# Group statistics of a two-layer convolution: one operand in PSUM or as a scalar

## The edit

In `local_var` the deviations of the means go to PSUM (`spread`, in the bank of `pst`) and are copied back to SBUF, so that the square has one operand in PSUM and one in SBUF; the sums with the variances are written to PSUM too. In `scales` the two products rs * rs * vare become one tensor_scalar with two scalar operands, whose result lies in PSUM (`spot`), as does that of the next instruction; the scale is a tensor_scalar with rs as its scalar; the offset takes the mean from `pst` instead of from its copy in SBUF.

```diff
--- before.py
+++ after.py
@@ -403,11 +403,10 @@
     taps_hi = [sb(f"taps_hi{i}", [H, OC, PITCH], F16) for i in range(2)]
     taps_lo = [sb(f"taps_lo{i}", [H, OC, PITCH], F16) for i in range(2)]
     bnp = sb("bnp", [H, GC * SUBS, 6])
-    columns = sb("columns", [H, 13])
-    names = ("msum", "vsum", "gm", "vare", "sd", "rs", "s1", "s2", "s3")
-    col = {n: columns[:, i:i + 1] for i, n in enumerate(names)}
-    scale = [columns[:, 9 + i:10 + i] for i in range(2)]
-    offset = [columns[:, 11 + i:12 + i] for i in range(2)]
+    columns = sb("columns", [H, 10])
+    col = {n: columns[:, i:i + 1] for i, n in enumerate(("msum", "vsum", "gm", "vare", "sd", "rs"))}
+    scale = [columns[:, 6 + i:7 + i] for i in range(2)]
+    offset = [columns[:, 8 + i:9 + i] for i in range(2)]
 
     def psum(name, shape):
         return ctx.enter_context(nc.psum_tensor(name, shape, F32))
@@ -417,6 +416,8 @@
     p1 = [psum(f"p1_{i}", [H, BC, TR]) for i in range(2)]
     pw = psum("pw", [H, BANK])
     pst = psum("pst", [H, BANK])
+    spot = {n: pst[:, 2 + i:3 + i] for i, n in enumerate(("s2", "s3"))}
+    spread = pst[:, 8:8 + 2 * GC * SUBS].rearrange("p (n s) -> p n s", s=2)
 
     raw_loaded = [sem(f"raw_loaded{i}") for i in range(2)]
     full_loaded = sem("full_loaded")
@@ -779,23 +780,25 @@
 
 
         def local_var(v):
-            base = 3 * v.group
+            base = 4 * v.group
             need(dve, mean_ready, v.group + 1)
             need(dve, scales_ready, v.group)
             dve.tensor_copy(col["gm"][:], pst[:, 0:1]).then_inc(mean_chain, 1)
             need(dve, mean_chain, base + 1)
             means = bnp[:, :, 1:6:3]
-            dve.tensor_scalar(means, means, col["gm"][:, 0:1], None, ALU.subtract).then_inc(mean_chain, 1)
+            dve.tensor_scalar(spread, means, col["gm"][:, 0:1], None, ALU.subtract).then_inc(mean_chain, 1)
             need(dve, mean_chain, base + 2)
-            dve.tensor_tensor(means, means, means, ALU.mult).then_inc(mean_chain, 1)
+            dve.tensor_copy(means, spread).then_inc(mean_chain, 1)
             need(dve, mean_chain, base + 3)
-            dve.scalar_tensor_tensor(means, bnp[:, :, 2:6:3], 2.0 / BANK, means, ALU.mult, ALU.add).then_inc(var_sum, 1)
+            dve.tensor_tensor(spread, spread, means, ALU.mult).then_inc(mean_chain, 1)
+            need(dve, mean_chain, base + 4)
+            dve.scalar_tensor_tensor(spread, bnp[:, :, 2:6:3], 2.0 / BANK, spread, ALU.mult, ALU.add).then_inc(var_sum, 1)
             need(dve, var_sum, v.group + 1)
-            dve.tensor_reduce(col["vsum"][:], means, AX.XY, ALU.add).then_inc(var_local, 1)
+            dve.tensor_reduce(col["vsum"][:], spread, AX.XY, ALU.add).then_inc(var_local, 1)
 
 
         def scales(v, part):
-            base = 5 * v.group
+            base = 4 * v.group
             if part == 0:
                 need(dve, var_ready, v.group + 1)
                 dve.tensor_scalar(col["vare"][:], pst[:, 1:2], EPS, None, ALU.add).then_inc(vare_ready, 1)
@@ -804,16 +807,15 @@
             need(dve, sd_ready, v.group + 1)
             dve.reciprocal(col["rs"][:], col["sd"][:]).then_inc(scale_chain, 1)
             need(dve, scale_chain, base + 1)
-            dve.tensor_tensor(col["s1"][:], col["rs"][:], col["rs"][:], ALU.mult).then_inc(scale_chain, 1)
+            dve.tensor_scalar(spot["s2"], col["rs"][:], col["rs"][:, 0:1], col["vare"][:, 0:1], ALU.mult,
+                              ALU.mult).then_inc(scale_chain, 1)
             need(dve, scale_chain, base + 2)
-            dve.tensor_tensor(col["s2"][:], col["s1"][:], col["vare"][:], ALU.mult).then_inc(scale_chain, 1)
+            dve.tensor_scalar(spot["s3"], spot["s2"], -0.5 * SX, 1.5 * SX, ALU.mult, ALU.add).then_inc(scale_chain, 1)
             need(dve, scale_chain, base + 3)
-            dve.tensor_scalar(col["s3"][:], col["s2"][:], -0.5 * SX, 1.5 * SX, ALU.mult, ALU.add).then_inc(scale_chain, 1)
+            need(dve, norm_done, FILLS * GC * (v.group - 1))
+            dve.tensor_scalar(scale[v.gslot][:], spot["s3"], col["rs"][:, 0:1], None, ALU.mult).then_inc(scale_chain, 1)
             need(dve, scale_chain, base + 4)
-            need(dve, norm_done, FILLS * GC * (v.group - 1))
-            dve.tensor_tensor(scale[v.gslot][:], col["rs"][:], col["s3"][:], ALU.mult).then_inc(scale_chain, 1)
-            need(dve, scale_chain, base + 5)
-            dve.scalar_tensor_tensor(offset[v.gslot][:], col["gm"][:], -1.0, scale[v.gslot][:], ALU.mult,
+            dve.scalar_tensor_tensor(offset[v.gslot][:], pst[:, 0:1], -1.0, scale[v.gslot][:], ALU.mult,
                                      ALU.mult).then_inc(scales_ready, 1)
 
 
```

## The program it belongs to

```python
def _gn(v, G=32, eps=1e-5):                 # group norm, 3 channels in a group
    g = v.reshape(B_, G, C_ // G, H_, W_)
    m = jnp.mean(g, axis=(2, 3, 4), keepdims=True)
    s = jnp.var(g, axis=(2, 3, 4), keepdims=True)
    return ((g - m) / jnp.sqrt(s + eps)).reshape(v.shape)
...
# x: (32, 96, 128, 128) f32
# layer 0: depthwise 3x3, its weights made per sample from the pooled, normalised x
x = x + _L0_conv_ref(_gn(x), w1, gamma, beta, running_mean, running_var, w2, b2, bias)
# layer 1: depthwise 9x9, one kernel per channel, from diff_metric
x = x + _L1_conv_ref(_gn(x), diff_metric)
```

## Where the time went without the edit

| | |
|---|---|
| time, median of 3 runs | 4570.4 us |
| time of the profiled execution | 4558.68 us |
| its span | 4556.9 us |
| TensorE busy | 3565.1 us (78%) |
| VectorE busy | 3624.2 us (80%) |
| GpSimd busy | 3130.1 us (69%) |
| ScalarE busy | 2450.3 us (54%) |
| mean granted TensorE clock | 0.959 |

### One profiled run, no edit

The page is one execution under the profiler, slowest core; times in us unless marked ns, Lnnn a source line. Parts: engine busy times, 40 slices in busy tenths (PEclk is TensorE's granted clock), DMA queues, the critical chain, the costliest instruction groups (busy, mean ns, idle before and its releaser), DMA issues.

```text
span 4556.9 us, 131282 instructions
## 1 busy us (share of the span) xinstructions
PE 3565.1 (78%) x49888; PEld 3380.3 (74%) x49888; DVE 3624.2 (80%) x5077; ACT 2450.3 (54%) x4940; POOL 3130.1 (69%) x1207
## 2 busy tenths in 40 slices
PE   0000268899998899989999898999888989998986
PEld 0000167888888888888888888888888888888875
DVE  8999557788888788887788788888787888887883
ACT  0000245666666666666666666666666666666642
POOL 1000297777778787788878787888777788877840
PEclk9999988999999999999999999999999999999998
DMA  9999324666666666776666666666666677666666
GB/s 402 429 428 428 137 65 107 158 157 163 159 162 162 157 164 161 170 168 159 161 166 162 164 161 157 166 160 166 156 159 166 157 169 169 163 158 164 161 142 159
DMA packets 648646, 833.99 MB, mean 183 GB/s; under 512 B 94016, under 2 KB 586272, under 8 KB 623424
## 3 DMA queue, kind: packets, MB, share of 16 engines
q1 hardware_dynamic: 248416, 623.04, 50.6%
q10 hardware_dynamic: 399584, 202.05, 16.7%
HBM read 433.69 MB, written 202.46 MB: 140 GB/s over the span
## 4 chain that ended last, share of the span: by engine, by line
PE 48%; DMA 11%; DVE 10%; issue 9%; SPq 7%; ACT 4%; ACTq 0%; DVEq 0%; POOL 0%
PE p L905 23%; PE p L948 18%; DMA halo_top<-tile_lo 9%; SPq L556 6%; PE pt L915 6%; DVE columns L809 2%; DVE columns L814 2%; ACT tile_hi L644 2%; ACT raw L616 2%; DVE tile_lo L823 1%; DVE strip L762 1%; DMA raw<-in_x_dram 1%; DVE x1row L753 1%; PE pw L882 1%; DVE strip L830 1%
## 5 line engine op out<-in xcount | busy, mean ns | idle before, releaser
L714 POOL TENSOR_TENSOR band<-mask,wrow 128x1548 f32<-128x1548 f32 x768 | 2460.7, 3210 | 750.4 <-PE p L905 748.4
L905 PE MATMUL p<-x_hi,band 128*128 128x127 f16 (+1 forms) x13824 | 1282.9, 222 | 61.8 <-issue 30.3
L905 PE MATMUL p<-x_lo,band 128*128 128x127 f16 (+1 forms) x6912 | 1216.4, 222 | 0.3 <-issue 0.3
L948 PE MATMUL p<-taps_hi,tile_hi 128*128 128x192 f16 (+2 forms) x4224 | 1045.0, 252 | 185.9 <-DMA halo_top<-tile_lo 176.4
L905 PEld LDWEIGHTS p<-x_hi,band 128*128 128x128 f16 x13824 | 1103.3, 100 | 68.6 <-issue 66.2
L616 ACT ACTIVATE raw<-raw,table 128x128 f32<-128x128 f32 x2304 | 916.9, 484 | 248.4 <-DMA raw<-in_x_dram 194.5
L948 PE MATMUL p<-taps_lo,tile_hi 128*128 128x192 f16 (+2 forms) x4224 | 1043.4, 251 | 0.0
L948 PE MATMUL p<-taps_hi,tile_lo 128*128 128x192 f16 (+2 forms) x4224 | 1007.7, 251 | 0.0
L644 ACT ACTIVATE tile_hi<-pt 128x512 f16<-128x512 f32 x768 | 442.7, 589 | 950.2 <-PE pt L915 950.0
L823 DVE TENSOR_TENSOR tile_lo<-pt,tile_hi 128x512 f16<-128x512 f32 x768 | 513.2, 688 | 531.6 <-ACT tile_hi L644 521.1
L762 DVE STREAM_TRANSPOSE strip<-x1row 128x1024 f32<-128x1024 f32 x384 | 891.1, 2321 | 0.0
(11 more groups left out here) (137 smaller groups left out, 4263.8 us busy)
## 6 DMA issues: line engine op xcount, KB each, us to landing
piece<-in_x_dram SPq DMA_DIRECT2D x96, 2048.0 KB, 21.8
out_dram<-strip SPq DMA_DIRECT2D x384, 512.0 KB, 6.7
raw<-in_x_dram ACTq DMA_DIRECT2D x288, 512.0 KB, 5.5
x_full<-in_x_dram ACTq DMA_DIRECT2D x96, 512.0 KB, 4.3
halo_bottom<-tile_hi SPq DMA_DIRECT2D x192, 160.0 KB, 2.7
halo_top<-tile_hi SPq DMA_DIRECT2D x192, 160.0 KB, 3.3
halo_bottom<-tile_hi SPq DMA_DIRECT2D x384, 80.0 KB, 2.3
halo_top<-tile_hi SPq DMA_DIRECT2D x384, 80.0 KB, 2.5
```

Of the source, the lines that this page charges most:

```text
L714: nc.gpsimd.tensor_tensor(band_words(q).rearrange("p (n a j) -> p n a j", n=n, j=K0), t["mask0"][:].rearrange("p (a j) -> p a j", j=K0).un ...
L905: ins = nc.tensor.matmul(p0[q % 2][:, b, first:last], band, x[:, image, first + dx - 1:last + dx - 1], start=n == 0, stop=n == len(work) - 1)
L948: ins = nc.tensor.matmul(dst, data, taps, start=n == 0, stop=n == len(work) - 1, skip_group_check=True)
```

## Timing with the edit

Faster: a run takes 4.6% less time than it did.

The changed kernel takes 4363.94 us, the median of 4 runs (4353.65 to 4367.28), against 4571.7 us of the kernel before beside it: a ratio of 0.9543, 95% interval 0.9513 to 0.9573, or 208 us less. Its profiled span is 4351.8 us, 205.1 us less than the 4556.9 us of before.

What follows compares the result with a forecast made beforehand. The prediction took VectorE's scale chain, with TensorE waiting for `norm`, as the bound once in three channels. Waits of 164 us less 10 for the mean part, plus 20 of clock, made 174: 4570 - 174 is about 4396 us, range 4350 to 4450.

Steps and rivals of the forecast that it cites:

- The main cause: Scale part on VectorE: replacing three slow one-element instructions saves 5.9 us per group, 190 us in 32 groups.
- That the wait is for GpSimd: VectorE instructions with two SBUF tensor operands wait for GpSimd; the three in the scale part average 957, 2939 and 2518 ns.
- That scalar operands don't wait: Scale part on VectorE: instructions with scalars only don't wait for GpSimd; the three that remain take perhaps 0.2 us each.
- the strongest way to the other side: Scale part: SBUF scalars wait for GpSimd as tensors do, about 4580 us; chances given: within 0.3% 0.04, slower 0.02.
- the rule that the prediction worked with: VectorE instructions with two SBUF tensors wait for GpSimd; those with a PSUM tensor or scalars only don't; about 0.16 us expected.
- That the mean part gains nothing: Mean part on VectorE: no gain; the added copy and PSUM accesses cost about 0.3 us per group, 10 us in all.
- The sum: Whole kernel: 154 us of TensorE's waits net of the mean part, plus 20 us of clock, 174 us less.
- waits for the normalised strip: TensorE waiting for ScalarE's `norm`: 164.4 us in 32 groups, 5.1 us each, the most TensorE can get back.
- the clock: TensorE after the wait, at granted clock 0.50: 1.9 us per group recoverable, some 60 us, of which a third counted.
- what is given back: Halo copies and evacuations behind TensorE's recovered clock take their fixed time; only a third of some 60 us was counted.
- the prediction's picture: Once in three channels, VectorE's statistics columns set the end; ScalarE waits with `norm`, TensorE for `norm`, 5.1 us per group.

## Afterwards

### Why the prediction was right

**The main cause.** Three one-element VectorE instructions per group, products of two columns in SBUF, waited until a running GpSimd instruction ended: 957, 2939 and 2518 ns in the mean for work of 0.16 us. (One wait of 10.1 us in the first group lifts the first mean, whose median is 680 ns.) The change makes two instructions of the three, each with one tensor and the other factors as scalar operands, and takes one of the two tensors of the last instruction from PSUM. So the chain that makes scale and offset, five instructions before and four after, fell from 6.82 to 0.82 us. ScalarE's `norm` and TensorE behind it wait for this chain in every group: 6.0 us in 32 groups are 192 us, and the kernel takes 208 us less (4571.7 to 4363.9, ratio 0.9543, interval 0.9513 to 0.9573).

**That the wait is for GpSimd** the prediction inferred from the ends of the slow instructions, which coincide with those of GpSimd's band products. The start and length (us) of the two slowest in one group, and of the two band products that run then, in the kernel before:

```profile
2524.80 3.13 DVE L809 TENSOR_TENSOR columns<-columns 128x1 f32<-128x1 f32 x1
2528.25 2.83 DVE L814 TENSOR_TENSOR columns<-columns 128x1 f32<-128x1 f32 x1
```
```profile
2524.71 6.35 POOL L714 TENSOR_TENSOR band<-mask,wrow 128x1548 f32<-128x1548 f32 x2
```

It is so throughout that trace: of the 32 executions of each of the three products, 31, 30 and 28 start while GpSimd runs, every one of these ends 12 to 20 ns after a GpSimd instruction does, and the others take 0.16 us. The inference holds under a change of GpSimd too: with each band product of 3210 ns in the kernel before issued as two of 1698 ns, the medians of the two slowest instructions fell from 3122 and 2830 ns to 1618 and 1326 ns, and the kernel took 4515.5 us (one execution). The Trainium skill has the rule in "SBUF — State Buffer", section "Who interferes with whom": a VectorE instruction with two SBUF inputs contends with a GpSimd instruction that reads SBUF, and one with a single SBUF input outside the two-port modes does not. The traces agree with it on both sides: the two-tensor products waited in the kernel before, and the one-tensor forms of the changed kernel, with GpSimd running in 31 of 32 groups, took 166 to 281 ns and never waited.

**That scalar operands don't wait** was the doubtful step; the strongest way to the other side was a scalar from SBUF that waits as a tensor does, at 4580 us. It fell: with the intermediate results kept in SBUF, so that each product has one SBUF tensor, one or two SBUF scalars and an SBUF result, the two products took 273 and 214 ns, GpSimd running in 31 of 32 groups, and the kernel 4368.6 us (ratio 0.9558, interval 0.9535 to 0.958). The same section of the Trainium skill counts tensor_scalar among the instructions that can enter a two-port mode and then contend, when its operands allow; in these one-element columns no wait of that kind shows. In the mean part one does. The subtraction of the mean there is a tensor_scalar of 48 elements with one SBUF tensor, one SBUF scalar and, before the change, an SBUF result. GpSimd is idle when it comes in all groups but the first, and there it waited: 894 ns against a median of 260 ns, ending 54 ns after a band product did. With the result in PSUM, in the second line, no execution took over 291 ns, although GpSimd was running in the first group there too (min/median/max in ns):

```profile
L788 DVE TENSOR_SCALAR bnp<-bnp,columns x32: 257/260/894, 682.8 to 4444.4; 128x48 f32<-128x48 f32 x32
```
```profile
L789 DVE TENSOR_SCALAR pst<-bnp,columns x32: 284/288/291, 684.2 to 4237.5; 128x48 f32<-128x48 f32 x32
```

So the rule that the prediction worked with, that an instruction whose second operand is a scalar doesn't wait, is too wide; it held for the one-element products on which the forecast rests.

**That the mean part gains nothing** was right as far as can be seen. It was costed at 0.3 us per group, 10 us in all, for the added copy and the accesses to PSUM. With only the mean part changed the kernel took 4568.8 us, a ratio of 0.9999 with an interval of 0.9981 to 1.0017, so a cost of more than some 8 us is ruled out; with only the scale part changed it took 4368.7 us, the whole gain. GpSimd is idle when the mean part runs, but for the one subtraction above, so its product of two SBUF tensors took 226 ns before and had no wait to lose.

**The sum** came out at 174 us, and the two profiled spans differ by 205.1 us (the medians by 208). It was 164 us of waits for the normalised strip, less 10 us for the mean part, plus 20 us of clock, and the term that was mis-sized is the clock, with what is given back behind it. TensorE used to stand idle for 5.1 us per group and restart at a granted clock of 0.50. I put the work slowed by that at some 60 us in all and counted a third, because the halo copies and the evacuations were to give the rest, 40 us, back. The busy time of TensorE fell by 69.3 us with the same matmuls; its busy time at the low level fell from 286 to 143 us, and half of that difference is 72 us. Of the idle time 135.8 us went. The wait for the strip fell by 163.5 us (164.4 to 0.9), so some 28 us were given back: the wait for the evacuation of layer 0 rose from 13.1 to 41.5 us, and the wait for the halo copies didn't grow (176.4 and 174.2 us). So the 31 us that the sum lacks are some 9 us of clock, 12 us given back less than I took off, and the 10 us for the mean part, which no run shows. 69.3 + 135.8 = 205.1 us, the difference of the two spans.

**That nothing else carries the gain** was tested by putting 6.2 us of other VectorE work, a reduction with one SBUF tensor that took 6.14 to 6.23 us each time and so waited for no one, ahead of the scale chain in the changed kernel: 4556.4 us, a ratio to the kernel before of 0.999 (0.9976 to 1.0003), with a busy time of TensorE of 3567.4 us and a wait for the strip of 167.3 us, as before the change. GpSimd or another engine set free adds nothing that can be seen: the interval allows some 11 us, and as the delay is 0.2 us longer than what was saved, my estimate of the most that could hide is 16 us.

**What the prediction's picture had too narrow** is the place. It said that the end is set by the scale chain and by TensorE's wait for `norm`. The same 6.2 us one step later, where no scale is worked out, made 4531.3 us, a ratio to the kernel before of 0.9935 against 0.9543 for the changed kernel, so they still cost 167 to 179 us, with 148.8 us of waits for the evacuation of layer 0 and TensorE's busy time at 3573.7 us. So a gap of 6 us in VectorE's program holds up TensorE there almost as much. My reading is that it is more than the two PSUM banks of layer 0 cover; no run has another number of banks. The wait for `norm` was where the delay showed, and not the only path by which it could cost.

### What to carry to other kernels

Look for tiny VectorE instructions whose mean is near the length of a GpSimd instruction, and see whether they are products of two SBUF tensors that end when a GpSimd instruction ends. If one factor of a one-element product is a column per partition, pass it as the scalar operand of a tensor_scalar; for the two products that was enough here, with their results in SBUF (4368.6 us). Where two tensors are needed, as for the offset, one of them in PSUM kept the instruction at 158 ns. Don't take the scalar form as safe for wider operands: the tensor_scalar of 48 elements waited once, SBUF to SBUF. Putting the mean part through PSUM gained nothing that can be seen, as GpSimd is nearly always idle at that point (ratio 0.9999). And where TensorE stands idle long enough for its clock to fall, count the slow restart with the wait: here it was 69 of 205 us.

### What the runs showed of the hardware that I had not expected

- A scalar_tensor_tensor with two SBUF tensors waits too: 249 ns in the mean before, because GpSimd was idle when it came in 31 of 32 groups (in the other it took 3042 ns), but 1473 ns with the band product in two halves, when GpSimd was running in 29 groups and it waited in all of them. With one of the two tensors in PSUM, in the changed kernel, GpSimd was running in 31 groups and it took 158 ns in the mean and 159 at most. A short mean doesn't say that a form is free of the wait.
- A tensor_scalar of 128x48 elements in float32, with its tensor, its scalar and its result in SBUF, waits for GpSimd as well. It met a GpSimd instruction with 0.8 to 1.1 us left to run in one group of each of three runs: in the kernel before, with only the scale part changed and with the band product in two halves it took 894, 1077 and 1178 ns there, and 258 to 265 ns otherwise.
- Three dependent products don't wait once and then go: after the first wait GpSimd's next instruction has begun, and the next product waits for that one as well (0.65, 3.13 and 2.83 us in one group).
- The one-element tensor_scalar with two scalars takes 273 to 281 ns, against 154 to 166 ns for one with constants and 214 to 219 ns with one scalar.
